# Three small-head attentions: head rows stacked by DMAs, preparation and softmax in one block, inverse sums per unit

## The chip, the cores and the metric

One Trainium2 chip, all 8 of its cores. Every core runs the same program; cores 0 to 3 hold the first of two sequences, cores 4 to 7 the second, and each core computes its whole sequence of 1024 tokens. The metric is the device time of the slowest core, in microseconds (us).

## The reference

The input is (2, 1024, 128) in f32. Eight residual branches follow each other, each on a layer norm of x:

- causal attention with 16 heads of 8 columns and rotary positions ("rope");
- a stack of six layers (windowed attention and a gated feed-forward);
- attention over all tokens with low-rank queries, keys and values ("latent", not causal, 16 heads of 8);
- the same stack of six layers again;
- causal attention without positions, 16 heads of 8 ("plain");
- experts with a top-64 choice, an attention in segments, the experts again.

What the change touches are the three attentions with 16 heads of 8 columns, in short:

```
q, k, v = project(layernorm(x))                      # rope turns q and k; latent adds biases
scores  = einsum('bhqd,bhkd->bhqk', q, k) / scale    # 16 heads, d = 8; causal mask in rope and plain
attn    = exp(scores - max) / sum(exp(scores - max))
x       = x + (attn @ v) @ W_out                     # latent adds a bias
```

## The kernel before

`small_head_attention` (from line 931) is called three times, as rope, latent and plain. x lies transposed, features on 128 partitions and 1024 tokens in the free dimension. Each call loads its constants while `layernorm` runs, and then has two blocks, each closed by a clear of its semaphores and a barrier of all engines.

**Preparation block** (`units`, `tiles`, `project`, `fill_tile`, `keep_tile`, `turned`). A unit here is the queries or the keys of 512 tokens, four units in all. TensorE projects (line 1041); VectorE turns and adds (`turned`, lines 1105 to 1124) into QK. To keep f32 accuracy in bf16 products, QK is split into three bf16 parts: ScalarE casts the high part (line 1177), VectorE makes the remainder R1 (line 1146), ScalarE casts the middle part (line 1182), VectorE makes the low part (line 1151). TensorE then stacks, for each unit and each pair of heads, six copies of parts into 48 of 64 rows (`fill_tile`, line 1058: three products with 0/1 matrices STACK), into PSUM; ScalarE and VectorE take turns in copying these 32 tiles to QS and KS (`keep_tile`, lines 1127, 1130, 1159, 1162), with ones in KS rows 48 to 50. The eight value tiles take the same way.

**Softmax block.** A unit here is 256 queries (chunk `cq`) times 4 heads (`hg`), 16 units; a step is a unit with 128 keys. A list `jobs`, worked through in one order by TensorE and VectorE, runs ahead of the steps on a ring of three PSUM banks: "max" (scores with queries on partitions, reduced by VectorE, line 1380), "turn" (TensorE transposes the four columns of negative maxima, line 1311; VectorE copies them as two bf16 parts, lines 1391 and 1393; SyncE copies these into rows 48 and 49 of QS by four DMAs, line 1414, waiting for the unit before to land). With those rows in the stack the scores of a step come out less their maximum (line 1264), ScalarE applies the exponential (line 1365), TensorE weighs the values (line 1283; column 8 of V is one, so the sum of the weights comes with the output), and ScalarE copies the unit's output to OS (line 1353). At the end of each chunk of four units come a "sums" job (line 1316), a reciprocal on VectorE (line 1395), four "share" jobs that spread the inverse sums over partitions (line 1322) with a multiplication on VectorE each (line 1398), and "out" (output product, line 1328, and the addition to x, line 1402). In causal attentions the masks of diagonal blocks are added by TensorE as products (`masked`, line 1246).

TensorE's order is written out: at step n its scores, then the jobs due before n + 0.5, at odd n the weighing of two earlier steps, then the other jobs.

Of the kernel before, what the change touches and what calls it, by code (L numbers as in the profile page):

```python
# [10 lines left out]
ALU = mybir.AluOpType  # L11
# [902 lines left out]
ROWS = len(Q_PARTS) * HD  # L914
# [6 lines left out]
def small_head_attention(nc, C, X, kind, w_d, tab_d, cols_d, brow_d, load_ahead=None):  # L921

    causal = kind != "latent"
    scale = float(np.float32(1.0) / np.sqrt(np.float32(HEADS + 64 + 64 if kind == "latent" else HD)))
    UNITS_QK = 2 * NC
    ctx = ExitStack()
    with ctx:
# [4 lines left out]
        n_tab_in = 112 if kind == "plain" else 128  # L940
# [8 lines left out]
        STACK = sb("h_stack", [P, 2, 3, HP, P], BF16)  # L949
        ONES = sb("h_ones", [P, 1])  # L950
        SUMS = sb("h_sums", [P, 4, HEADS])
        SHARE = sb("h_share", [HEADS, 4, P])
# [9 lines left out]
        NP = sb("h_np", [4, RING, 2, FT], BF16)  # L962
        E = sb("h_e", [P, EBUF, 2, 2, FT])
        OS = sb("h_os", [P, 8, FT])
        RD = sb("h_rd", [HEADS, FT])
        ON = sb("h_on", [P, 4, FT])
        PB = C.banks

        S0 = Signals(nc, "w_in tab_in zeros_done", "load_")

        def loads(sp):

            sp.dma_start(W[:, :, :], w_d.rearrange("p (n f) -> p n f", f=P)).then_inc(S0["w_in"], 16)
            sp.dma_start(COLS[:, :], cols_d[:, :]).then_inc(S0["w_in"], 16)
            sp.dma_start(BROW[:, :], brow_d[:, :]).then_inc(S0["w_in"], 16)
            if kind != "plain":
                sp.dma_start(tab[:, :, :], tab_d[:, :, :]).then_inc(S0["tab_in"], 16)
            sp.dma_start(halves[:, :, :], C.d["h_halves"][:, :, :]).then_inc(S0["tab_in"], 16)
            sp.dma_start(maskq[:, :, :], C.d["h_maskq"][:, :, :]).then_inc(S0["tab_in"], 16)
            sp.dma_start(maskk[:, :, :], C.d["h_maskk"][:, :, :]).then_inc(S0["tab_in"], 16)  # L980
            sp.dma_start(STACK[:, :, :, :, :], C.d["h_stack"][:, :, :, :, :]).then_inc(S0["tab_in"], 16)
            sp.dma_start(ONES[:, :], C.d["h_ones"][:, :]).then_inc(S0["tab_in"], 16)
            sp.dma_start(SUMS[:, :, :], C.d["h_sums"][:, :, :]).then_inc(S0["tab_in"], 16)
            sp.dma_start(SHARE[:, :, :], C.d["h_share"][:, :, :]).then_inc(S0["tab_in"], 16)
            if load_ahead:
                load_ahead(sp)
# [19 lines left out]


        units = [(which, slice(CH * c, CH * c + CH)) for which in range(2) for c in range(NC)]
        tiles = [("values", t, 0) for t in range(KT)] + [("rows", u, hp) for u in range(UNITS_QK) for hp in range(HP)]

        kept_by = [0] + [KT + HP * max(i - 2, 0) for i in range(1, UNITS_QK + 3)]

        def bank_of(x, u):
            if kind == "rope":
                return {"a": 0, "b": 2}[x] + u % 2
            if kind == "plain":
                return u % 2
            return {"a": 0, "b": 1, "c": 2 + u % 2}[x]

        S = Signals(nc, "ct_ps ct_done a_ps b_ps c_ps t1_done t2_done t3_done qk_done hi_done r1_done mid_done low_done "  # L1020
                        "tile_ps act_tile dve_tile", "prep_")

        def keep_tile(s, eng, copy, add, done):

            what, i, hp = tiles[s]
            eng.wait_ge(S["tile_ps"], s + 1)
            ps = PB[:, 4 + s % 4, :]
            if what == "values":
                copy(V[:, i, :, 0:HD], ps[:, 0:DM].rearrange("p (h d) -> p h d", d=HD)).then_inc(S[done], 1)
            else:  # L1030
                which, at = units[i]
                if which:
                    add(KS[:, hp, at], ps).then_inc(S[done], 1)
                else:
                    copy(QS[:, hp, at], ps).then_inc(S[done], 1)

        with nc.Block() as block:
            @block.tensor
            def _(pe):
                def project(x, u, w, src):  # L1040
                    nc.tensor.matmul(PB[:, bank_of(x, u), :], w, src, start=True, stop=True).then_inc(S[x + "_ps"], 1)

                def fill_tile(s):
                    what, i, hp = tiles[s]

                    if s >= 4:
                        pe.wait_ge(S["dve_tile" if s % 2 else "act_tile"], (s - 4) // 2 + 1)
                    ps = PB[:, 4 + s % 4, :]
                    if what == "values" and kind == "latent":
                        nc.tensor.matmul(ps[:, 0:DM], CT[64:P, P * i:P * i + P], W[64:P, w_v, :], start=True, stop=False)  # L1050
                        nc.tensor.matmul(ps[:, 0:DM], BROW[0:1, DM:DM + P], BROW[0:1, 0:DM], start=False, stop=True).then_inc(S["tile_ps"], 1)
                    elif what == "values":
                        nc.tensor.matmul(ps[:, 0:DM], XN[:, P * i:P * i + P], W[:, w_v, :], start=True, stop=True).then_inc(S["tile_ps"], 1)
                    else:
                        which, at = units[i]
                        pe.wait_ge(S["low_done"], i + 1)
# [3 lines left out]
                        last.then_inc(S["tile_ps"], 1)  # L1060

                pe.wait_ge(S0["w_in"], 48)
                if kind == "latent":
                    for c in range(NC):
                        nc.tensor.matmul(PB[:, 6 + c, :], W[:, w_ct, :], XN[:, CH * c:CH * c + CH],
                                         start=True, stop=True).then_inc(S["ct_ps"], 1)
                    pe.wait_ge(S["ct_done"], NC)
                for u, (which, at) in enumerate(units):
                    if kind == "latent":
                        lo = 64 * which  # L1070
                        ct = CT[lo:lo + 64, at]
                        if u >= 2:
                            pe.wait_ge(S["qk_done"], u - 1)
                        project("c", u, W[lo:lo + 64, (w_qc, w_kc)[which], :], ct)
                        wr, wrr, src = (W[0:64, w_qr, :], W[0:64, w_qrr, :], ct) if which == 0 else (W[:, w_kr, :], W[:, w_krr, :], XN[:, at])
                        if u:
                            pe.wait_ge(S["t1_done"], u)
                        project("a", u, wr, src)
                        if u:
                            pe.wait_ge(S["t2_done"], u)  # L1080
                        project("b", u, wrr, src)
                    else:
                        if u >= 2:
                            pe.wait_ge(S["qk_done"], u - 1)
                        if kind == "rope":
                            project("a", u, W[:, (w_q, w_k)[which], :], XN[:, at])
                            project("b", u, W[:, (w_qr, w_kr)[which], :], XN[:, at])
                        else:
                            project("c", u, W[:, (w_q, w_k)[which], :], XN[:, at])
                    if u == 1:  # L1090
                        for s in range(KT):
                            fill_tile(s)

                pe.wait_ge(S0["tab_in"], n_tab_in)
                for s in range(KT, len(tiles)):
                    fill_tile(s)

            @block.vector
            def _(dve):
                def turned(u):  # L1100
                    which, at = units[u]
                    cb = 3 * which
                    if kind != "plain":
                        dve.wait_ge(S["a_ps"], u + 1)
                        nc.vector.scalar_tensor_tensor(out=T1[:, u % 2, :], in0=PB[:, bank_of("a", u), :], scalar=COLS[:, cb:cb + 1],
                                                       in1=tab[:, 0, at], op0=ALU.add, op1=ALU.mult).then_inc(S["t1_done"], 1)
                        dve.wait_ge(S["b_ps"], u + 1)
                        nc.vector.scalar_tensor_tensor(out=T2[:, u % 2, :], in0=PB[:, bank_of("b", u), :], scalar=COLS[:, cb + 1:cb + 2],
                                                       in1=tab[:, 1, at], op0=ALU.add, op1=ALU.mult).then_inc(S["t2_done"], 1)
                        dve.wait_ge(S["t1_done"], u + 1)  # L1110
# [1144 lines left out]
```

## Time and profile before

| | |
|---|---|
| three timed runs | 2984.58, 2996.74, 3005.98 us; median 2996.74 |
| profiled execution | span 3003.6 us on its slowest core, core 6; no time beside the span is recorded for it |
| spans of the eight cores | 2957.3 to 3003.6 us |
| TensorE, VectorE, ScalarE, GpSimd busy | 2605.7, 2096.9, 1710.4, 1399.8 us |
| rope attention | 8.9 to 241.3 us, of which preparation 18.1 to 63.9 |
| latent attention | 1153.2 to 1456.7 us, of which preparation 1163.1 to 1224.8 |
| plain attention | 2368.7 to 2589.9 us, of which preparation 2381.4 to 2414.7 |

Busy shares over the whole span say little here, as the stages have different limits; the three attentions are 758 of the 3003.6 us. A TensorE clock of 1.00 in the profile is 2.4 GHz, 0.50 is 1.2 GHz. TensorE's instructions are pipelined, so that the durations of several overlap.

### The profile page before, as it was taken

What the parts mean: (1) busy time and instruction counts of PE and PEld (TensorE: products, weight loads), DVE (VectorE), ACT (ScalarE), POOL (GpSimd) and SP (SyncE); (2) the same over time, 40 slices, a digit from 0 to 9 for tenths busy, and PEclk for the clock granted to TensorE, in tenths of its full rate; (3) what the DMA queues carried; (4) which work ended last, traced back from release to release, by engine and by line L of the source; (5) the groups of instructions that cost most, each with busy time, mean ns of one, the idle gap of its engine ahead of it and who ended that gap; (6) DMA issues with size and microseconds to landing.
All of it is one profiled execution on the core that took longest, in us unless ns stands there. A gap on an engine that the chain in (4) does not pass through costs nothing. (4 is left out here: it accounts for less than half of the span.)

```text
span 3003.6 us, 96471 instructions; the slowest of 8 cores (2957.3 to 3003.6 us)
## 1 busy us (share of the span) xinstructions
PE 2605.7 (87%) x39794; PEld 1858.3 (62%) x39992; DVE 2096.9 (70%) x3899; ACT 1710.4 (57%) x3085; POOL 1399.8 (47%) x1526
## 2 busy tenths in 40 slices
PE   6996899999999987899689999999999689569985
PEld 3543777777777773334367777777777354347763
DVE  5764788878887862898378788878886377434545
ACT  2454677777777762465567777777776435322221
POOL 0005777777787750000387777777775000203310
PEclk8896999999999996899799999999999789777977
DMA  1003223233333221000222323333222200100000
GB/s 55 2 2 95 70 79 86 79 85 81 82 80 82 67 58 49 1 2 2 81 77 75 87 78 84 81 84 81 82 59 73 88 2 2 73 8 1 2 2 8
DMA packets 88780, 163.88 MB, mean 55 GB/s; under 512 B 20180, under 2 KB 23647, under 8 KB 86936
## 3 DMA queue, kind: packets, MB, share of 16 engines
q1 hardware_dynamic: 88344, 157.69, 18.8%
q8 instruction: 319, 5.23, 0.7%
q14 instruction: 117, 0.96, 0.1%
HBM read 56.23 MB, written 0.52 MB: 19 GB/s over the span
## 5 line engine op out<-in xcount | busy, mean ns | idle before, releaser
L712 POOL TENSOR_TENSOR f_t<-f_t 128x512 f32<-128x512 f32 x384 | 489.7, 1276 | 267.8 <-DVE f_t L579 252.7
L576 DVE TENSOR_TENSOR f_t<-banks,f_lt 128x512 f32<-128x512 f32 x384 | 262.5, 684 | 263.3 <-POOL f_lt L697 253.9
L1365 ACT ACTIVATE h_e<-banks 128x1024 f32<-128x1024 f32 (+1 forms) x288 | 274.5, 978 | 258.7 <-PE banks L1264 164.7
L726 POOL TENSOR_TENSOR f_qn<-f_t,f_rn 128x512 f32<-128x512 f32 x384 | 401.0, 1044 | 16.1
L1380 DVE TENSOR_REDUCE h_nm<-banks 128x1 f32<-128x512 f32 (+3 forms) x640 | 352.2, 600 | 53.2 <-PE banks L1246 30.7
L442 ACT ACTIVATE f_sq<-banks 128x512 f32<-128x512 f32 x384 | 227.2, 592 | 181.1 <-PE banks L282 179.8
L301 PE MATMUL banks<-c_ident,f_qn 128*128 128x128 f32 x1536 | 252.8, 288 | 32.1 <-ACT f_pt L472 15.6
L579 DVE TENSOR_TENSOR f_t<-banks,f_lt 128x512 f32<-128x512 f32 x384 | 261.4, 681 | 0.0
L588 DVE TENSOR_REDUCE f_ns<-f_sq 128x8 f32<-128x512 f32 x384 | 251.9, 656 | 0.0
L114 POOL MEMSET f_xh<- 128x1 f32 x2 | 0.2, 98 | 531.5 <-POOLq L38 531.5
L346 PEld LDWEIGHTS banks<-f_pt,f_v 64*64 64x64 f32 x12288 | 197.5, 135 | 71.2 <-issue 71.2
L319 PE MATMUL banks<-f_k,f_q 64*32 64x64 f32 x12288 | 214.9, 220 | 29.1 <-issue 2.1
L280 PE MATMUL banks<-f_wh,f_xl 128*128 128x512 f32 x384 | 210.9, 549 | 28.8 <-POOL f_wl L685 18.3
L1299 PE MATMUL banks<-h_ks,h_qs 64*128 64x512 bf16 (+3 forms) x640 | 211.0, 387 | 22.0 <-PEq L38 7.5
L704 POOL TENSOR_TENSOR f_pn<-f_pr,f_ri 128x512 f32<-128x512 f32 x192 | 200.6, 1045 | 57.7 <-DVE f_ri L616 57.2
L319 PEld LDWEIGHTS banks<-f_k,f_q 64*32 64x32 f32 x12288 | 183.5, 108 | 62.2 <-issue 62.2
L346 PE MATMUL banks<-f_pt,f_v 64*64 64x32 f32 x12288 | 218.8, 221 | 0.0
L301 PEld LDWEIGHTS banks<-c_ident,f_qn 128*128 128x128 f32 x1536 | 163.2, 142 | 67.8 <-issue 28.9
L363 PE MATMUL banks<-f_ot,f_wo 128*128 128x128 f32 x1536 | 190.6, 277 | 4.1 <-DVE f_h L641 0.8
L363 PEld LDWEIGHTS banks<-f_ot,f_wo 128*128 128x128 f32 x1536 | 179.0, 192 | 13.3 <-issue 13.1
L597 DVE TENSOR_REDUCE f_nm<-banks 128x8 f32<-128x512 f32 x192 | 132.3, 689 | 71.0 <-PE banks L319 68.3
L1264 PE MATMUL banks<-h_qs,h_ks 64*128 64x256 bf16 (+1 forms) x1152 | 171.8, 282 | 2.7 <-ACT h_e L1365 2.5
(252 smaller groups left out, 5841.1 us busy)
## 6 DMA issues: line engine op xcount, KB each, us to landing
f_v<-f_vt SPq DMA_DIRECT2D x576, 128.0 KB
f_v<-f_vt SPq DMA_DIRECT2D x384, 64.0 KB
f_wraw<-in_f_wa SPq DMA_DIRECT2D x60, 256.0 KB, 3.5
f_w<-in_f_w SPq DMA_DIRECT2D x12, 533.0 KB, 4.4
f_wo<-in_f_wo SPq DMA_DIRECT2D x12, 512.0 KB, 5.0
h_stack<-in_h_stack SPq DMA_DIRECT2D x3, 1536.0 KB, 9.1
h_qs<-h_np SPq DMA_DIRECT2D x192, 1.0 KB
f_k<-in_f_wa SPq DMA_DIRECT2D x2, 1536.0 KB, 8.0
```

Of the source, the lines that this page charges most:

```text
L301: last = nc.tensor.transpose(TURN_PS[:, P * j:P * j + P], QN[:, m % 2, P * j:P * j + P], C.ident[:, :])
L319: last = nc.tensor.matmul(S_PS[WIN * w:WIN * w + WIN, KW * hp:KW * hp + KW], Q[rows, k % 2, hp, WIN * w:WIN * w + WIN], K[rows, k % KBUF, ...
L346: last = nc.tensor.matmul(O_PS[DH * c:DH * c + DH, r, at:at + WIN], V[rows, k % 2, w, a, i, :], PT[rows, u % 2, i, WIN * w:WIN * w + WIN], ...
L363: last = nc.tensor.matmul(WO_PS, WO[:, layer % 2, b, :], OT[:, k % 2, b, :], start=(b == 0), stop=(b == HP - 1), skip_group_check=True)
L442: nc.scalar.activation(SQ[:, n % 2, :], QK_PS[n % 2], ACT.Square).then_inc(S["sq_done"], 1)
L576: nc.vector.tensor_tensor(T1[:, n % 2, :].rearrange("p (h d) -> p h d", d=DH), src, table(2 * kind), ALU.mult).then_inc(S["rot_done"], 1)
L579: nc.vector.tensor_tensor(T2[:, n % 2, :].rearrange("p (h r d) -> p h r d", r=2, d=DH // 2), turned, LT[:, k % 2, DH * (2 * kind + 1):DH * ...
L588: nc.vector.tensor_reduce(out=NS[:, g % 2, BH * half:BH * half + BH], in_=SQ[:, n % 2, :].rearrange("p (h d) -> p h d", d=DH), axis=AX, op ...
L712: nc.gpsimd.tensor_tensor(T3[:, n % 3, :], T1[:, n % 2, :], T2[:, n % 2, :], ALU.add).then_inc(S["t3_done"], 1)
L726: nc.gpsimd.tensor_tensor(QN[:, m % 2, :].rearrange("p (h d) -> p h d", d=DH), T3[:, m % 3, :].rearrange("p (h d) -> p h d", d=DH), RN[:, ...
L1365: nc.scalar.activation(E[:, n % EBUF, :, :, c0:FT], ps[:, :, :, c0:FT], ACT.Exp, scale=scale).then_inc(S["exp_done"], 1)
L1380: nc.vector.tensor_reduce(out=NM[:, u % RING, k, qt, 2 * a + j:2 * a + j + 1], in_=ps[:, 0:width(cq, qt, k)], axis=AX, op=ALU.max, negate= ...
```

## The change

- The weights' and tables' columns are put in another order (`HEAD_ROWS`), so that a row of PARTS is (half a, column d, pair of heads). Slots of the stack interleave: row 64a + 8d + slot.
- The stacking products, their evictions, STACK and ONES go. SyncE copies PARTS into QS and KS by DMA, one per slot: 6 for each of the four units, 128 pieces of 1 KB each. Rows of slots 6 and 7 are loaded from constants.
- The low part is made by GpSimd instead of VectorE. The units' order becomes queries, keys of the first 512 tokens, then of the others (latent: keys first).
- Preparation and softmax are one block. TensorE goes on to the jobs when all of QK and the values are made; the first maximum of a chunk pair waits for the units that it needs (`made0_in` to `made3_in`). Projections use more banks; values go to banks 6 and 7 and are copied by ScalarE.
- Turn: GpSimd splits the maxima into two bf16 parts, TensorE turns both in one product, ScalarE copies the 8 rows, SyncE writes them with two DMAs a unit instead of four.
- Inverse sums: per unit, TensorE spreads the sums with one 128x128 product ("share"), ScalarE takes the logarithm and then the exponential of its negative, GpSimd multiplies. "sums" and the reciprocal go. The output's PSUM bank has two halves that units alternate in.
- Diagonal masks stay products on TensorE.

The core of the diff:

```diff
-ROWS = len(Q_PARTS) * HD
+SLOTS_QK = len(Q_PARTS)
+KROWS = SLOTS_QK + 2
...
-            sp.dma_start(STACK[:, :, :, :, :], C.d["h_stack"][:, :, :, :, :]).then_inc(S0["tab_in"], 16)
+            for slot in range(SLOTS_QK, KROWS):
+                sp.dma_start(KS[slot::KROWS, :, :], C.d["h_rest"][1, :, :, :]).then_inc(S0["rest_in"], 16)
+                sp.dma_start(QS[slot::KROWS, :, :], C.d["h_rest"][0, :, :, :]).then_inc(S0["rest_in"], 16)
...
+        order = [(0, 0), (1, 0), (0, 1), (1, 1)] if causal else [(1, 0), (1, 1), (0, 0), (0, 1)]
...
-                        for part in range(3):
-                            last = nc.tensor.matmul(ps, STACK[:, which, part, hp, :], PARTS[:, which, part, at],
-                                                    start=(part == 0), stop=(part == 2))
...
+                for u, (which, c, at) in enumerate(made):
+                    dst, parts = (KS, K_PARTS) if which else (QS, Q_PARTS)
+                    for part, done in enumerate(("hi_done", "mid_done", "low_done")):
+                        sp.wait_ge(S[done], u + 1)
+                        for slot in range(SLOTS_QK):
+                            if parts[slot] == part:
+                                sp.dma_start(dst[slot::KROWS, :, at], PARTS[:, which, part, at]).then_inc(S[f"made{u}_in"], 16)
...
+        def share_step(u):
+            return ends[u] + LAG + 2
+
+        for u, (cq, hg) in enumerate(units):
+            late = [(share_step(u), "share", (u,))] + ([(share_step(u) + 4, "out", (cq,))] if hg == 3 else [])
...
-                    if kt == 0 and u:
-                        pe.wait_ge(S["os_done"], u)
+                    if kt == 0 and u >= 2:
+                        pe.wait_ge(S["os_done"], u - 1)
...
+                        if i == first_max[u] and hg == 0 and cq % 2 == 0:
+                            for v, (which, c, at) in enumerate(made):
+                                if (c == cq // 2) if causal else (cq == 0 and which == 1 or which == 0 and c == cq // 2):
+                                    pe.wait_ge(S[f"made{v}_in"], 16 * SLOTS_QK)
...
+                        pe.wait_ge(S["nl_done"], u + 1)
                         for qt in range(2):
-                            last = nc.tensor.transpose(ps[0:4, P * qt:P * qt + P], NM[:, u % RING, 0, qt, :], C.ident[:, :])
+                            last = nc.tensor.matmul(ps[0:8, P * qt:P * qt + P], NB[:, u % RING, qt, :, :, :].rearrange("p a s j -> p (a s j)"),
+                                                    C.identb[:, :], start=True, stop=True, skip_group_check=True)
...
+                        u, = args
+                        pe.wait_ge(S["os_done"], u + 1)
+                        last = nc.tensor.matmul(ps[:, 0:FT], SHARE[:, :], OS[:, u % 8, :], start=True, stop=True)
...
+                def log_sums(i):
+                    u, = jobs[i][2]
+                    act.wait_ge(S["job_ps"], i + 1)
+                    if u >= 4:
+                        act.wait_ge(S["on_done"], u - 3)
+                    nc.scalar.activation(RD[:, u % 4, :], PB[:, JOB_BANKS[i % len(JOB_BANKS)], 0:FT],
+                                         ACT.Ln).then_inc(S["kept_done"], 1)
+
+                def inverse_sums(u):
+                    act.wait_ge(S["kept_done"], taken(place["share", (u,)])[1])
+                    nc.scalar.activation(RD[:, u % 4, :], RD[:, u % 4, :], ACT.Exp, scale=-1.0).then_inc(S["rd_done"], 1)
...
+                for i in range(n_made + 1):
+                    if i < n_made:
+                        turned(i)
+                    if i:
+                        rest(i - 1)
...
+                def low(u):
+                    which, c, at = made[u]
+                    pool.wait_ge(S["mid_done"], u + 1)
+                    nc.gpsimd.tensor_tensor(PARTS[:, which, 2, at], R1[:, u % 2, :], PARTS[:, which, 1, at], ALU.subtract).then_inc(S["low_done"], 1)
+
+                def split_maxima(u):
...
+                    nc.gpsimd.tensor_copy(NB[:, u % RING, :, :, 0, :], src).then_inc(S["nh_done"], 1)
+                    pool.wait_ge(S["nh_done"], u + 1)
+                    nc.gpsimd.tensor_tensor(NB[:, u % RING, :, :, 1, :], src, NB[:, u % RING, :, :, 0, :],
+                                            ALU.subtract).then_inc(S["nl_done"], 1)
+
+                def normalise(u):
+                    pool.wait_ge(S["rd_done"], u + 1)
...
+                    nc.gpsimd.tensor_tensor(ON[:, u % 8, :], OS[:, u % 8, :], RD[:, u % 4, :], ALU.mult).then_inc(S["on_done"], 1)
```

## Rows read from the trace of the kernel before

**Rows 1.** Busy time by stage: window, length, busy PE, PEld, DVE, ACT, POOL; clock; DMA.

```profile
18.10:63.90 45.80, 34.25 (x126) 15.98 (x129) 25.38 (x40) 15.59 (x29) 0.00 (x0) 0.89 0.10 32
1163.10:1224.80 61.70, 55.25 (x154) 24.56 (x156) 28.75 (x44) 16.80 (x31) 0.00 (x0) 0.73 0.04 14
1224.80:1456.70 231.90, 210.26 (x1920) 86.52 (x1920) 186.74 (x328) 131.13 (x145) 0.00 (x0) 0.88 0.01 2
2381.40:2414.70 33.30, 27.91 (x118) 13.21 (x121) 19.82 (x32) 15.62 (x29) 0.00 (x0) 0.95 0.37 117
```

**Rows 2.** Groups of instructions, rope preparation: count, busy us, mean ns, idle before.

```profile
L1058 PE MATMUL banks<-h_parts,h_stack 128*128 128x512 bf16 x94 | 21.1, 379 | 2.3 <-DVE h_parts L1151 1.2 <-ACT h_qs L1159 1.0
L1130 DVE TENSOR_SCALAR h_ks<-banks,h_ones 128x512 bf16<-128x512 f32 x8 | 6.0, 751 | 3.8 <-PE banks L1058 3.8
```

**Rows 3.** Order of time, TensorE, rope and latent preparation: start us, us, instruction.

```profile
18.10 5.37 PE L1041 MATMUL banks<-h_xn,h_w 128*128 128x512 f32 x8 [3.05 <-PEq L38]
23.31 1.05 PE L1053 MATMUL banks<-h_w,h_xn 128*128 128x128 f32 x8
33.09 5.07 PE L1041 MATMUL banks<-h_xn,h_w 128*128 128x512 f32 x8
...
1163.08 3.75 PE L1065 MATMUL banks<-h_xn,h_w 128*128 128x512 f32 x4 [3.25 <-PEq L38]
1178.94 0.79 PE L1051 MATMUL banks<-h_brow 1*128 1x128 f32 x2
1189.73 2.07 PE L1041 MATMUL banks<-h_ct,h_w 64*128 64x512 f32 x2
```

**Rows 4.** SyncE's row copies; DMA issues with landing; busy time of one slice.

```profile
2419.79 19.50 SPq L1414 DMA_DIRECT2D h_qs<-h_np  x20
...
s_v<-in_s_pmv SPq DMA_DIRECT2D x8, 64.0 KB, 2.8
...
2392.00:2394.00 2.00, 2.00 (x11) 0.88 (x9) 1.49 (x3) 1.96 (x4) 0.00 (x0) 1.00 0.53 149
```

**Rows 5.** Groups of instructions: GpSimd over the whole span, ScalarE's output copy.

```profile
L685 POOL TENSOR_TENSOR f_wl<-f_k,f_wh 128x512 fp32r<-128x512 f32 x12 | 15.0, 1280 | 21.4 <-ACT f_wh L429 21.4
L718 POOL TENSOR_SCALAR f_rn<-f_rw 128x16 f32<-128x16 f32 x192 | 47.3, 246 | 78.6 <-ACT f_rw L451 78.6
L743 POOL TENSOR_TENSOR x<-x,f_z 128x256 f32<-128x256 f32 x8 | 5.8, 727 | 51.1 <-DVE f_z L650 51.1
...
L1353 ACT COPY h_os<-banks 128x256 f32<-128x256 f32 x16 | 5.9, 367 | 0.8 <-PE banks L1283 0.8
```

**Rows 6.** Groups of instructions of the latent softmax, VectorE and ScalarE.

```profile
L1380 DVE TENSOR_REDUCE h_nm<-banks 128x1 f32<-128x512 f32 x256 | 160.2, 679 | 14.1 <-PE banks L1299 13.5
L1365 ACT ACTIVATE h_e<-banks 128x1024 f32<-128x1024 f32 x128 | 126.9, 1024 | 87.9 <-PE banks L1264 87.6
```

**Rows 7.** Order of time, VectorE, latent softmax: the second turned-row copy of units.

```profile
1237.25 0.41 DVE L1393 TENSOR_TENSOR h_np<-banks,h_np 4x256 bf16<-4x256 f32 x1
1334.17 0.41 DVE L1393 TENSOR_TENSOR h_np<-banks,h_np 4x256 bf16<-4x256 f32 x1
1345.00 0.41 DVE L1393 TENSOR_TENSOR h_np<-banks,h_np 4x256 bf16<-4x256 f32 x1
1367.73 0.41 DVE L1393 TENSOR_TENSOR h_np<-banks,h_np 4x256 bf16<-4x256 f32 x1
1427.23 0.41 DVE L1393 TENSOR_TENSOR h_np<-banks,h_np 4x256 bf16<-4x256 f32 x1
```

**Rows 8.** Busy time by stage, as rows 1: two slices at a chunk end.

```profile
1348.00:1350.00 2.00, 0.70 (x6) 0.40 (x10) 2.00 (x3) 0.97 (x1) 0.00 (x0) 1.00 0.00 1
1350.00:1352.00 2.00, 2.00 (x21) 0.76 (x21) 0.62 (x2) 0.00 (x0) 0.00 (x0) 0.54 0.00 0
```

**Rows 9.** Order of time, ScalarE and VectorE, the latent softmax's last two steps.

```profile
1444.26 0.37 ACT L1353 COPY h_os<-banks 128x256 f32<-128x256 f32 x1 [0.76 <-PE banks L1283]
1456.17 0.48 DVE L1402 SCALAR_TENSOR_TENSOR x<-banks,h_cols,x 128x256 f32<-128x256 f32 x1 [3.93 <-PE banks L1328]
```

More of the change, by code:

```diff
@@ L1004, in small_head_attention @@
             w_out = 8
-        units = [(which, slice(CH * c, CH * c + CH)) for which in range(2) for c in range(NC)]
-        tiles = [("values", t, 0) for t in range(KT)] + [("rows", u, hp) for u in range(UNITS_QK) for hp in range(HP)]
-        kept_by = [0] + [KT + HP * max(i - 2, 0) for i in range(1, UNITS_QK + 3)]
+        order = [(0, 0), (1, 0), (0, 1), (1, 1)] if causal else [(1, 0), (1, 1), (0, 0), (0, 1)]
+        made = [(which, c, slice(CH * c, CH * c + CH)) for which, c in order]
+        n_made = len(made)
@@ L1013, in bank_of @@
         def bank_of(x, u):
[L1014 to L1035, printed above, removed]
@@ L1201, in first_col, with diagonal @@
             return max(0, P * kt - FT * cq) if causal else 0
+        def diagonal(n):
+            u, kt = steps[n]
+            return causal and P * kt >= FT * units[u][0]
         def key_pieces(cq):
             return 2 if not causal or (cq + 1) * FT > CH else 1
+        joined = [sum(key_pieces(units[v][0]) == 2 for v in range(u + 1)) for u in range(n_units)]
         def width(cq, qt, k):
@@ L1234, in small_head_attention @@
         last_max = [max(i for i, (n, what, args) in enumerate(jobs) if what == "max" and args[0] == u) for u in range(n_units)]
-        joined = [sum(key_pieces(units[v][0]) == 2 for v in range(u + 1)) for u in range(n_units)]
-        S = Signals(nc, "job_ps job_done nm_done n1_done rows_in st_done exp_done pv_done os_done", "soft_")
-        with nc.Block() as block:
+        first_max = [min(i for i, (n, what, args) in enumerate(jobs) if what == "max" and args[0] == u) for u in range(n_units)]
@@ new lines, in _ @@
+                act.wait_ge(S0["zeros_done"], 2)
+                for u in range(n_made):
+                    part(u, 0)
+                    part(u, 1)
+                    if u in (1, 2):
+                        b = u - 1
+                        act.wait_ge(S["v_ps"], b + 1)
+                        nc.scalar.copy(V[:, 4 * b:4 * b + 4, :, 0:HD],
+                                       PB[:, 6 + b, :].rearrange("p (t h d) -> p t h d", t=4, d=HD)).then_inc(S["v_done"], 1)
+                kept, i, logged = 0, 0, 0
@@ new lines, in rest @@
+                def rest(u):
+                    which, c, at = made[u]
+                    dve.wait_ge(S["hi_done"], u + 1)
+                    if u >= 2:
+                        dve.wait_ge(S["mid_done"], u - 1)
+                        dve.wait_ge(S["low_done"], u - 1)
+                    nc.vector.tensor_tensor(R1[:, u % 2, :], QK[:, u % 2, :], PARTS[:, which, 0, at], ALU.subtract).then_inc(S["r1_done"], 1)
+                dve.wait_ge(S0["cols_in"], 32)
+                if kind != "plain":
+                    dve.wait_ge(S0["tab_in"], 16)
```

452 lines of the change are left out of this document (210 added, 242 removed).

## The prediction

> **What bounds the kernel now.** I read three views, in this order. First the busy times by stage [rows 1]: each of the three small-head attentions has a preparation block (rope 45.8 us, latent 61.7, plain 33.3) and a softmax block (latent 231.9). TensorE, busy 210 us of that, and VectorE, 187, share the bound; ScalarE is busy 131, and GpSimd has nothing to do in any of these blocks. Then the groups of one preparation [rows 2]: 32 tiles of three bf16 products each fill TensorE for 21.1 us, and 32 evictions wait for them, the dearest at 0.75 us. Then the order of time inside the latent softmax [rows 7]: one unit's maxima are "turned" every 10.83 us (1334.17 to 1345.00), but 22.7 us pass to the next one, because a chunk ends there. Sixteen such rows run from 1237.25 to 1427.23: 15 intervals at 10.83 are 162.5, so 27.5 of 190.0 us belong to three chunk ends, about 9 each.
>
> A chunk end is serial: four sums products, a reciprocal on VectorE, four share products, four multiplications, all through TensorE's in-order queue. In it TensorE is busy 0.70 of 2 us, and in the next 2 us its granted clock is 0.54 [rows 8], the lower of its two levels (1.2 and 2.4 GHz); the work that follows runs at half speed.
>
> **Part 1, preparation: stacking by DMA and one block.** Removed: 96 products, 32 evictions, one barrier and the wait for the last constants. Added: 24 DMAs of 128 KB per attention on SP's queue (three slots of the high part, two of the middle, one of the low, for each of four units), 4 loads of rest rows (1 MB) for 1.5 MB of stacking matrices, and the low part moved from VectorE to GpSimd. The softmax now starts when the first two units' rows (three in latent) have landed, so I follow the chain that makes them.
>
> Rope: TensorE starts at 18.1 [rows 3]. Its first four projections take 5.4 us, the values twice 1.05, the next four 5.1; nothing makes it wait any more, so unit 2's second projection ends at 28.2. VectorE, in steps of 0.7 us like the evictions [rows 2], has that unit at 29.7 and only then makes unit 1's remainder, which stands behind it in the program: 30.4. ScalarE's cast: 31.1. GpSimd's subtraction costs 1.28 us [rows 5]: 32.4. One DMA remains. Its landing is not in this trace. Below: 1 KB row copies, four a unit, go at 3.9 us a unit [rows 4], 0.56 us of issue each, so some 1.7 us behind the last issue. Above: a 64 KB load into 16 partitions among eight takes 2.8 us. I take 2.3 and get 35 instead of 63.9: **-29 us** (-27 to -31).
>
> Latent: a pass takes 0.94 us there against 0.63 in rope [rows 3], so the clock is at its lower level, and I leave it there. From 1163.1: two products (3.75 us), six projections at the same 1.87, values 10.8 (1178.94 to 1189.73) and three projections put unit 2's last one at 1194. VectorE's addition, unit 1's remainder, unit 3's four steps and unit 2's remainder (each 0.7, and the program's order) end near 1199.9; cast, GpSimd, one issue and the landing add 4.8, some waiting 0.8: first maximum near 1205.5 instead of 1224.8: **-19** (-14 to -24, by how soon the clock rises).
>
> Plain: the chain would be through at 2393, but the expert weights (4 MB) are issued on SP just before and occupy the DMA engines until about 2393: in the slice 2392 to 2394 their share falls to 0.53 at 149 GB/s [rows 4], so 281 GB/s when busy. Twelve DMAs of 131 KB behind them take 1.57 MB / 281 = 5.6 us, landing 1.7: about 2400 instead of 2414.7: **-15** (-9 to -20).
>
> The row says 281 GB/s for a write into all partitions. The Trainium skill, SBUF — State Buffer, section on the DMA port swizzle, speaks against the change here: what counts is how many of the 16 ports the partitions reach, and partitions 8 apart reach eight. By it these twelve would take 11.2 us and plain would give -9; rope and latent, where DMAs are spread over ten microseconds, would stay. No run before shows it.
>
> Cover: SP's 24 issues at 0.4 to 0.56 us are 10 to 13 us in a window of that length, hidden except for the last; TensorE idles some 4 us before the softmax, so that starts at the lower clock, as it does now. The 16 units' row DMAs halve to two.
>
> **Part 2, the softmax's steady state.** Off VectorE per unit: the two copies of the turned rows (0.41 each [rows 7]). The maxima stay: 160.2 us for 256, 0.626 each [rows 6]; so 16 x 0.626 and the joining minimum are 10.2 us per unit in latent instead of 10.83. On GpSimd per unit: two tiny splits (between nothing and 0.25 us each; I take the 0.25 of 128x16 [rows 5]) and one multiplication (0.73). On ScalarE per unit: rows copy, logarithm, exponential, at 0.37 each if like the copy of the output (0.367), at most twice that: 1.1 us, 18 per attention on top of 131: it stays under the 190 available, but is third to saturate. On TensorE: one share product per unit, two passes of half of 0.63, so 0.6 us; the two small transposes that turn cheap are counted at nothing.
>
> New waits: the turn waits for GpSimd (minimum, two splits, hand-offs: about 1 us after the last maximum), with the next unit's maxima behind it in TensorE's queue; but today too it waits 0.63 us for its bank, one maximum behind. The share waits for ScalarE's output copy, and its bank is freed only after an exponential (0.99 us [rows 6]) that stands ahead of the logarithm, so VectorE, with two maxima in the other banks (1.25 us), may run dry for 0.2 to 0.6 us at each of the two jobs. These give back what VectorE gains: 10.2 + 0.8 = 11.0 per unit, +3 for 16 units. Bounds: 10.2 (-10) and 12.3 (+24).
>
> **Part 3, chunk ends.** The serial block is gone; of its 9 us the output product and addition (1.5) stay. -27.5 + 4.5 = **-23** in latent. Rope and plain have three chunk ends each, too; TensorE is nearer its bound there, so with the added share products I take **-18** each for body and chunk ends together (-5 to -30); latent's body is -20 (-33 to +1).
>
> **Part 4, the tail.** Today 12.0 us pass from the last output copy (1444.63) to the end of the residual (1456.65) [rows 9]. The new chain is one share, logarithm, exponential, multiplication, output product: I take 8 (6 to 12), **-4** each, -12. One clear of some 44 semaphores instead of two shorter ones at the end: +1 each, +3.
>
> **Sum.** -29 - 19 - 15 - 18 - 20 - 18 - 12 + 3 = -128. The profiled span is 3003.6 us, no other time is given for that execution; it stands 0.23% above the median of the runs, 2996.7. 3003.6 - 128 = 2875.6, and as a run like the median 2996.7 - 128 = 2868.7: **2869 us**. All terms at their good ends give about -190, at their bad ends about -60.
>
> **Rivals.** (A) The body gains nothing: the jobs' three banks, now freed by two engines, cost 1.5 to 2 us a unit, as much as the chunk ends. For it: ScalarE frees banks only between exponentials. Against: it idles 87.9 us in the latent softmax [rows 6]. Only preparation and tail remain: -63 - 12 + 3 = -72: 2925. Chance 0.17.
>
> (B) Stacking is slow: 128 pieces of 1 KB into 16 partitions move at a third of 281 GB/s, 1.4 us a DMA, the queue holds 24 x 1.4 = 34 us, and the first twelve end 17 us late, less some cover. Against: 64 KB into 16 partitions lands in 2.8 us [rows 4]. Preparation gives -20 rather than -63: 2912. Chance 0.12.
>
> (C) Slower: the clock. If the wait of the turn and of the share leave TensorE idle in every unit as the reciprocal does now [rows 8], its clock falls in every unit. A latent unit then lies between 10.83 and the 22.7 of the interval that held such a stretch [rows 7]; the middle, 16.8 less 0.8 as the serial work itself is gone, is 16, against today's average of 12.7 (190.0 / 15): +53; the causal units, shorter, half of that each: +53. +106 - 72 = +34: about 3030. It decides from 1.5 us per unit (72 / 48) beyond today's average. Against: the mean granted clock of the latent softmax is 0.88 though all 16 turns wait there already [rows 1]. Chance 0.06. The Trainium skill, TensorE: Matmul & The Clock Gate, section on a second failure mode, says the same: brief idling between groups of products that cycle through PSUM banks makes the clock swing; rows 8 agree.
>
> (D) No effect: the blocks do start earlier but another wait ends last, say the rows of the third unit or the loads at the head, and the body loses what the preparation gains: 2990. Chance 0.04.
>
> **Numbers.** The forecast has 0.61 (2815 to 2905 is its own range). 8 in 10 with the others: the low end takes the good bounds, -190, cut to -177; the high end takes in A and B: 2820 to 2935. A measurement of this kernel can tell about 1%, 30 us. Faster by more than 1% (below 2967): forecast, A and B, 0.90; within 1%: 0.05; slower: 0.05.
>
> **What would show it.** Right: no stacking products; first maxima near 35, 1205 and 2400 (less what comes before); turns in latent about 11 us apart throughout, with no gap of 20; granted clock near 1.00 in the middle of the softmax; from the last output copy to the residual about 8 us. Wrong: made rows landing more than 5 us after the last issue (B), VectorE idling before maxima by more than 1.5 us a unit (A), granted clock 0.5 spread over all units (C).

## The result, and the profile after

The changed kernel takes **2903.99 us** (median of all four runs) against 3001.15 for the kernel before; the ratio is **0.967** (95% interval 0.963 to 0.971), so the change saves 3.3%. The ratios, and the other times of whole runs here and below, are of executions in which no die was disturbed; of the changed kernel these are 2899.5, 2902.2 and 2905.8 us, 2902.2 in the middle. Forecast were 2869 us, with 2820 to 2935 as the range: the time lies inside it, 33 us above the forecast, between the forecast and rival A.

The profiled execution has a span of 2897.7 us on its slowest core, core 5 (before: 3003.6 on core 6). From the first projection to the end of the last residual the three attentions took 725.2 us before and take 614.3 now, 110.9 less; the spans differ by 105.9. The busy times by stage, preparation up to the first maximum and then the rest of the block, answer to [rows 1] (window; length, busy PE, PEld, DVE, ACT, POOL; granted clock; share and GB/s of the DMA engines). They are rope's preparation, latent's two stretches and plain's preparation:

```profile
19.15:35.75 16.60, 10.41 (x32) 5.38 (x33) 11.29 (x16) 6.48 (x11) 3.46 (x3) 0.81 0.66 157
1119.30:1155.83 36.53, 30.69 (x61) 14.53 (x62) 14.19 (x20) 8.23 (x13) 4.61 (x4) 0.59 0.39 94
1155.83:1374.21 218.38, 192.94 (x1888) 81.49 (x1888) 163.00 (x276) 143.35 (x192) 17.88 (x48) 0.92 0.02 5
2296.06:2319.95 23.89, 6.89 (x25) 3.81 (x26) 5.44 (x8) 6.86 (x11) 4.61 (x4) 0.64 1.02 261
```

The preparations take 16.6, 36.5 and 23.9 us where [rows 1] have 45.8, 61.7 and 33.3. These are the slowest core's; latent's lies between 31.9 and 36.6 on the eight cores. Latent's softmax has less VectorE work (163.0 instead of 186.7), yet it went only from 231.9 to 218.4 us. The order of time shows why. The place that matters in one unit of the latent body, TensorE with its waits in brackets:

```profile
1199.47 0.39 PE L1161 MATMUL banks<-h_ks,h_qs 64*128 64x512 bf16 x1
1200.29 0.27 PE L1169 MATMUL banks<-c_identb,h_nb 128*8 128x128 bf16 x2 [0.44 <-DVE h_nm L1376]
1200.86 0.70 PE L1174 MATMUL banks<-h_os,h_share 128*128 128x256 f32 x2 [0.30 <-DVE h_nm L1376]
1201.49 1.07 PE L1140 MATMUL banks<-h_e,h_v 128*32 128x256 f32 x16
1202.49 0.39 PE L1161 MATMUL banks<-h_ks,h_qs 64*128 64x512 bf16 x1
```

VectorE at the same place:

```profile
1199.53 1.88 DVE L1376 TENSOR_REDUCE h_nm<-banks 128x1 f32<-128x512 f32 x3
1202.92 1.29 DVE L1376 TENSOR_REDUCE h_nm<-banks 128x1 f32<-128x512 f32 x2 [1.51 <-PE banks L1161]
```

Turn (L1169), share (L1174) and weighing (L1140) stand in a row in TensorE's queue. No maximum's product comes out between 1199.47 and 1202.49, and VectorE, which had three ahead, runs dry (has nothing to reduce) for 1.51 us, once in each unit. The turned rows' copies, now on ScalarE, show what that makes of the unit and of a chunk end:

```profile
1201.02 0.35 ACT L1265 CAST h_np<-banks 8x256 bf16<-8x256 f32 x1
...
1212.70 0.34 ACT L1265 CAST h_np<-banks 8x256 bf16<-8x256 f32 x1
...
1224.37 0.34 ACT L1265 CAST h_np<-banks 8x256 bf16<-8x256 f32 x1
...
1238.25 0.35 ACT L1265 CAST h_np<-banks 8x256 bf16<-8x256 f32 x1
```

A unit takes 11.67 us (10.83 in [rows 7]), a chunk end 13.88 (22.7 there, the longest of three; the other two took 19.7 and 17.3). The granted clock stays at 1.00, the upper level, across the chunk end, where [rows 8] have 0.54 (columns as in the first fence):

```profile
1230.00:1236.00 6.00, 5.77 (x60) 3.28 (x60) 4.26 (x9) 2.85 (x4) 0.00 (x0) 1.00 0.01 3
```

From the first to the last turn latent takes 180.0 us instead of 190.0.

In plain SyncE's queue explains the short gain (its made DMAs, those that copy PARTS into QS and KS, in three stretches of the queue, and TensorE's first maximum):

```profile
2299.70 8.64 SPq L1074 DMA_DIRECT2D h_qs<-h_parts  x2
...
2307.77 3.08 SPq L1074 DMA_DIRECT2D h_qs<-h_parts  x5
2310.89 3.72 SPq L1074 DMA_DIRECT2D h_ks<-h_parts  x6
...
2319.95 0.29 PE L1161 MATMUL banks<-h_ks,h_qs 64*128 64x128 bf16 x2 [17.00 <-DMA h_ks<-h_parts]
```

The first made DMA holds SyncE for 8.0 us, the others take 0.6 each. Meanwhile the DMA engines are full (share 1.02 in the row of the stage above), with the experts' weights ahead; the last of these land at 2312.8. The last of the twelve DMAs that the first maximum needs has landed 5.2 us after its issue ended.

### The profile page after: what moved, and what is told of

Same layout as the page of the kernel before. It is cut to its first block and busy times, and to the rows that moved or that the text cites. A ratio compares the mean times of both kernels' runs of the same rounds, so it can differ in the third digit from the quotient of the medians.

```text
span 2897.7 us, 95883 instructions; the slowest of 8 cores (2855.2 to 2897.7 us)
## 1 busy us (share of the span) xinstructions
PE 2511.4 (87%) x39608; PEld 1809.6 (62%) x39608; DVE 1983.3 (68%) x3671; ACT 1723.2 (59%) x3175; POOL 1466.4 (51%) x1682
## 5 line engine op out<-in xcount | busy, mean ns | idle before, releaser
L1161 PE MATMUL banks<-h_ks,h_qs 64*128 64x512 bf16 (+3 forms) x640 | 202.7, 375 | 41.4 <-DMA h_ks<-h_parts 23.2
L363 PEld LDWEIGHTS banks<-f_ot,f_wo 128*128 128x128 f32 x1536 | 179.0, 192 | 13.2 <-issue 13.0
L436 ACT ACTIVATE f_pr<-f_sb 128x512 f32<-128x512 f32 x192 | 121.5, 633 | 87.1 <-DVE f_sb L604 85.7
L380 PE MATMUL banks<-f_xn,f_w 128*128 128x256 f32 (+1 forms) x576 | 153.4, 405 | 22.2 <-ACT f_xn L495 19.6
```

The costliest lines, as they stand in the source:

```text
L363: last = nc.tensor.matmul(WO_PS, WO[:, layer % 2, b, :], OT[:, k % 2, b, :], start=(b == 0), stop=(b == HP - 1), skip_group_check=True)
```

## The experiments

First the two places that fell short were moved, one at a time.

**Experts' loads later.** In `loads` the call goes, and it stands behind the row copies:

```diff
-            if load_ahead:
-                load_ahead(sp)
...
                     sp.dma_start(QS[row:row + 2, ...], NP[4 * a:4 * a + 4, u % RING, :]).then_inc(S["rows_in"], 16)
+                if load_ahead:
+                    load_ahead(sp)
```

> The changed kernel, but in the plain attention the nine DMAs of the experts' constants and weights (4 MB) are issued on SyncE behind the last unit's row copies instead of during the layer norm. Theory (the made DMAs wait for the experts' bytes: SyncE's first one is held 8.0 us, and the DMA engines are full from the block's start to the first maximum): SyncE then issues the twelve DMAs of the first two units in about 8 us from its first cast; first maximum about 11 to 13 us after the block's first projection instead of 23.9, the block itself starts some 2 us sooner after the layer norm, so 12 to 15 us in all (0.4 to 0.5 per cent). Rival (pieces of 1 KB into 16 partitions are slow by themselves, whatever stands ahead of them): the twelve DMAs still need 14 us or more, first maximum at 19 us or later, gain under 5 us.

Measured: 2882.8 to 2895.2 us, 18 below the changed kernel in the middle, more than the 12 to 15 expected. Plain's made DMAs and its first maximum:

```profile
2294.78 3.90 SPq L1072 DMA_DIRECT2D h_qs<-h_parts  x6
2298.72 3.73 SPq L1072 DMA_DIRECT2D h_ks<-h_parts  x6
...
2304.36 0.30 PE L1161 MATMUL banks<-h_ks,h_qs 64*128 64x128 bf16 x2 [5.14 <-DMA h_ks<-h_parts]
```

The first maximum comes 13.2 us after the block's first projection (2291.13) instead of 23.9, and the block starts 1.0 us after the layer norm's last row instead of 3.5. Together that is 13.2 of the 18 us; the rest was not taken apart. Twelve DMAs go out in 7.7 us, and the last has landed 1.8 us after its issue ended. The experts' bytes were the cause, not the strided pieces. The Trainium skill, SBUF — State Buffer, section on the DMA port swizzle, counts the ports that the partitions reach; by it the twelve would have needed 11.2 us in the forecast's working. The trace does not bear that estimate out: SyncE's issue paces them, as each lands 2.2 to 2.4 us after its issue begins, the first like the last. Where these pieces alone fill the DMA engines, in the changed kernel from 2314 to 2318, the engines move 231 GB/s, less than the 281 of the forecast and more than half of it.

**Share one and three steps later.** The weighing must now wait for the output copy itself, which the share had done for it:

```diff
-            return ends[u] + LAG + 2
+            return ends[u] + LAG + 3        # and + 5
...
-                    if kt == 0 and u >= 2:
-                        pe.wait_ge(S["os_done"], u - 1)
+                    if kt == 0 and u:
+                        pe.wait_ge(S["os_done"], u)
```

> The changed kernel, but each unit's share product is placed one step later in TensorE's order, in a step without weighing; the weighing of the next unit now waits itself for the output copy, as in the kernel before. Theory (turn and share stand side by side, so that VectorE gets no new maximum for 1.51 us in each unit, and a latent unit takes 11.67 instead of 10.83): the gap splits into two that the banks cover in part; VectorE's dry time falls below 1 us a unit, latent unit 11.0 to 11.3, latent body 6 to 10 us shorter, 12 to 25 us in all. Rival (what is added is work: 0.70 us of TensorE for the share and two banks freed by ScalarE, wherever they stand): latent unit 11.6 to 11.75, total within 4 us of the changed kernel.

> As the run before, but the share three steps later instead of one, again a step without weighing and further from the turn. Theory of the place: the same latent unit as one step later or up to 0.2 us shorter (10.9 to 11.3), as the three banks have recovered by then. Rival of the work: 11.6 to 11.75. If only one of the two moves helps, it is the neighbour of the turn that counts rather than the weighing behind it.

Measured, one step: 2881.1 and 2882.7 us, about 20 less than the changed kernel; latent unit 11.20, body 171.8 instead of 180.0. VectorE's dry time splits as the theory of the place said, into 0.44 and 0.61, together just above the 1 us expected:

```profile
1190.22 2.48 DVE L1376 TENSOR_REDUCE h_nm<-banks 128x1 f32<-128x512 f32 x4 [0.44 <-PE banks L1161]
...
1193.31 5.68 DVE L1376 TENSOR_REDUCE h_nm<-banks 128x1 f32<-128x512 f32 x9 [0.61 <-PE banks L1161]
```

Three steps: 2869.1 to 2879.4 us, about 30 less; units 11.0 to 11.2, body 170.6. The rival (work, wherever it stands) is out. Only part of the price can be moved away: about 0.6 us per share stays.

**Without the inverse sums.** No share job, no logarithm and exponential of sums; GpSimd multiplies OS by itself, so the outputs are not normalised. The weighing waits for the output copy itself, as above.

> The changed kernel without the inverse sums: no share product, no logarithm, no exponential of its negative; GpSimd multiplies each unit's output by itself, so the outputs are not normalised. Everything else, the turn by GpSimd, TensorE and ScalarE too, stays. It prices the share in the body. If the share is what lengthens the unit: latent unit 10.4 to 10.9 (VectorE's own work is 10.1). If the turn's new way (split on GpSimd, copy on ScalarE) is what costs: 11.3 or more stays. Tail some 1.5 us shorter in each attention; total 12 to 40 us below the changed kernel by the first, under 12 by the second.

Measured: 2855.3 and 2858.2 us, 45 less, a little more than expected. Unit 10.60 us, and VectorE's dry time falls to the turn's own:

```profile
1192.75 8.17 DVE L1373 TENSOR_REDUCE h_nm<-banks 128x1 f32<-128x512 f32 x13 [0.44 <-PE banks L1161]
```

So the share costs 1.07 us in a unit (11.67 - 10.60) and the turn's new way 0.44.

**The turned rows' copy back on VectorE.**

```diff
-        by_vector = [what in ("max", "out") for n, what, args in jobs]
+        by_vector = [what in ("max", "out", "turn") for n, what, args in jobs]
...
+                    elif what == "turn":
+                        nc.vector.tensor_copy(NP[:, u % RING, :], ps[0:8, 0:FT]).then_inc(S["job_done"], 1)
```

> The changed kernel, but the copy of the turned rows is given back to VectorE (one copy of 8 rows, 0.4 us, where ScalarE had it); GpSimd's split and the single turn product stay. Theory (VectorE runs dry because TensorE's queue has turn, share and weighing in a row with only three banks ahead): the copy fits into the dry 1.51 us, latent unit 11.6 to 11.8, total within 5 us of the changed kernel. Rival (the job banks are freed too late, as ScalarE copies only between exponentials of 1 us): latent unit 11.0 to 11.3, 15 to 25 us shorter in all.

Measured: 2901.9 and 2902.1 us, as the changed kernel; unit 11.68. The copy sits in the dry time, 0.40 of copy and 1.19 of idling instead of 1.51:

```profile
1200.51 0.40 DVE L1384 CAST h_np<-banks 8x256 bf16<-8x256 f32 x1
1202.10 8.17 DVE L1374 TENSOR_REDUCE h_nm<-banks 128x1 f32<-128x512 f32 x13 [1.19 <-PE banks L1161]
```

So the turn's bank, freed by ScalarE, is not what costs. The share's bank stays with ScalarE in this run. In the changed kernel the logarithm has freed it at 1201.98, before TensorE, behind the weighing, comes to the next maximum at 1202.49:

```profile
1201.60 0.38 ACT L1272 ACTIVATE h_rd<-banks 128x256 f32<-128x256 f32 x1 [0.23 <-PE banks L1174]
```

Rival A's mechanism, banks freed late by ScalarE, shows at neither.

**The four shares of a chunk together**, behind its last unit, which undoes "per unit" alone (the weighing waits for the output copy itself here too):

```diff
-            return ends[u] + LAG + 2
+            return ends[u - u % 4 + 3] + LAG + 2
```

> The changed kernel, but the four share products of a chunk stand together behind its last unit, as in the kernel before; logarithm, exponential and GpSimd's multiplication stay with each. It undoes the change's 'per unit' alone. If the gain at the chunk ends comes from the serial reciprocal on VectorE being gone, the sum over a chunk stays: in latent three units of 10.5 to 10.9 and one of 16 to 18.5, 48 to 52 us for the four (changed kernel 48.9, before 52.2 to 55.2), clock still 1.00 in the middle of the body, total within 8 us. If it comes from spreading the shares over the units, the chunk end takes 20 us or more, the clock falls there, and the total is 15 to 30 us longer.

Measured: 2902.8 and 2909.6 us, ratio to the kernel before 0.966 (0.962 to 0.970). In latent three units of 10.61 and one of 16.03 make 47.9 us, one less than the changed kernel's 48.9. The block at the chunk end is short:

```profile
1220.22 0.27 PE L1169 MATMUL banks<-c_identb,h_nb 128*8 128x128 bf16 x2 [0.44 <-DVE h_nm L1376]
1220.79 2.16 PE L1174 MATMUL banks<-h_os,h_share 128*128 128x256 f32 x8 [0.30 <-DVE h_nm L1376]
1222.88 1.07 PE L1140 MATMUL banks<-h_e,h_v 128*32 128x256 f32 x16
```

The granted clock is 1.00 there too. The whole latent body takes 175.8 us instead of 180.0; against that rope's takes 130 to 132 instead of 129, and the three tails 8 to 10 us instead of 5.5 to 7 (from the start of the last output copy to the end of the residual). The total is no clean price, as in the profile cores 0 and 1 ran plain's body at a granted clock of 0.81 (143.3 us on core 0, 131.4 to 132.3 on cores 2 to 7).

Spreading the inverse sums over units gains nothing in all where the change puts them. What is left to have shortened the chunk ends is that reciprocal and multiplications no longer stand between TensorE's products on VectorE; no run puts these back, so this is argued, not shown.

**The preparation in another order.** Remainders early, values last; ScalarE copies the values behind all its casts:

```diff
-                for i in range(n_made + 1):
-                    if i < n_made:
-                        turned(i)
-                    if i:
-                        rest(i - 1)
+                turned(0); turned(1); rest(0); rest(1)
+                for i in range(2, n_made):
+                    turned(i)
+                    rest(i)
...
-                    if u == 1:
+                    if u == n_made - 1:        # the values
```

> The changed kernel with the preparation in another order: VectorE makes the second unit's remainder straight after the first's, and each later unit's straight behind its own sum, instead of one unit late; TensorE makes the value tiles after all projections instead of after the second unit's. Theory (in latent the third unit's rows are late because their projections stand behind the values, 9.9 us on TensorE, and because SyncE still holds the second unit's last parts, whose remainder was made only at 1145.64): first maximum in latent 27 to 31 us after the block's start instead of 36.5; rope stays at 16 to 17, since SyncE issues twelve DMAs of 0.62 us in a row there; plain stays at 23 to 24 behind the experts' bytes. Total 5 to 9 us below the changed kernel. Rival (the landing of strided rows sets the start, not their making): latent stays at 35 or more, total within 2 us.

Measured: 2895.0 to 2899.1 us, ratio to the kernel before 0.963 (0.9605 to 0.9655). Latent's first maximum comes 25.6 us after the start instead of 36.5 (22.9 to 25.7 on the eight cores, 31.9 to 36.6 before), better than expected. In the changed kernel the second unit's remainder waits behind the third unit's sums, 9.88 us of them for the values, and SyncE, which works in order, issues the third unit's rows late (VectorE's rows, then the end of the wait on TensorE):

```profile
1141.49 0.75 DVE L1327 SCALAR_TENSOR_TENSOR h_t<-banks,h_cols,h_tab 128x512 f32<-128x512 f32 x1 [9.88 <-PE banks L1087]
...
1145.64 0.68 DVE L1355 TENSOR_TENSOR h_r<-h_qk,h_parts 128x512 f32<-128x512 f32 x1
...
1155.83 1.01 PE L1161 MATMUL banks<-h_ks,h_qs 64*128 64x512 bf16 x3 [5.84 <-DMA h_qs<-h_parts]
```

In rope the expectation missed: the first maximum moved out by 2 to 5 us on seven of eight cores, as it waits for the value copies behind all of ScalarE's casts:

```profile
40.02 0.30 PE L1161 MATMUL banks<-h_ks,h_qs 64*128 64x128 bf16 x2 [8.73 <-ACT h_v L1292]
```

Plain stayed at 24.2. The total shows 4 of latent's 11 us: beside rope's loss, plain's body ran at a granted clock of 0.81 on cores 0 to 3 in the profile (141.3 us on core 0 instead of 129.3).

**All together, then the order in latent alone.**

> All that helped together: experts' loads behind the row copies, share three steps later, the preparation's other order with the values last. If the gains add: loads 14, share 20 to 28, order 5 to 8, so about 40 to 50 us below the changed kernel, 2850 to 2865 us. Rival (a busier TensorE is granted less clock: with the share three steps later the plain body ran at 0.81 on cores 0, 3 and others): each stage gets shorter where the clock is 1.00, but the slowest core's span falls by only 20 to 35 us, 2868 to 2885.

> The best kernel so far, but the other order of the preparation (remainders early, values last) in latent alone. In rope TensorE had then waited for the two value copies, which ScalarE makes behind all its casts: first maximum 18.0 us after the block's start, against 16.6 in the changed kernel. Expected: rope 16.5 to 17, plain 12.5 to 13.5 instead of 14.1, latent 23 to 26 as before; 2 to 3 us in all, which the timing can hardly tell; so 2843 to 2855 us. If the values' place costs nothing in rope, 18 us stay.

Measured: with everything 2843.1 to 2872.8 us, ratio to the kernel before **0.9485** (0.944 to 0.953); with the new order in latent alone 2848.3 to 2849.2 us, **0.9456** (0.9415 to 0.950). The gains add: singly 18, 30 and 4 us, together 51. The totals of the two kernels cannot be told apart. Rope's first maximum, as the median of eight cores, is 17.0 us after the start in the changed kernel, 19.0 with everything and 17.05 with the order in latent alone; on the slowest core, the one of the expectation, it is 17.9, not 16.5 to 17. Plain's is 12.3.

**The turn moved too** (on the kernel of the order in latent alone, `TURN_BEHIND` 5 and 4 instead of 3):

> As the run before, but the turn stands behind five maxima of the next unit instead of three, so that it falls into a step without weighing. Theory of the place: TensorE's queue no longer has turn and weighing in a row, the 0.44 us for which VectorE ran dry there is covered; latent unit 10.6 to 11.0 instead of 11.0 to 11.2, 5 to 12 us in all. Rival (TensorE itself bounds now: with the share three steps later it is busy 0.94 of the body): unit stays at 11.0 to 11.2, total within 3 us. The rows go to the queues one step later and still have five steps to land; if they are late, the first scores of a unit wait and the unit is longer than 11.3.

> As the run before, with the turn behind four maxima: right behind the weighing and the maximum that follows it. Theory of the place: as TensorE has just done 1.07 us of weighing, VectorE has used up what was ahead, and the turn lengthens the dry time: latent unit 11.1 to 11.4. If only the distance from the split on GpSimd counts, it lies between three and five.

Measured: 2858.4 and 2860.3 us with five, 2851.9 and 2853.0 with four (ratio 0.947, 0.941 to 0.952). With five the latent unit is 11.75, longer than either theory said, and not because rows came late: no scores wait for them in the trace. The turn's 0.44 was in part a cover: without it the weighing waits 0.51 for the output copy. And at the weighing behind the turn's new place VectorE runs dry once more, so that a unit has 0.39, 0.60 and 0.61 us of dry time instead of 0.44 and 0.60:

```profile
1204.15 1.07 PE L1140 MATMUL banks<-h_e,h_v 128*32 128x256 f32 x16 [0.51 <-ACT h_os L1258]
...
1205.57 2.48 DVE L1384 TENSOR_REDUCE h_nm<-banks 128x1 f32<-128x512 f32 x4 [0.39 <-PE banks L1161]
1208.66 2.48 DVE L1384 TENSOR_REDUCE h_nm<-banks 128x1 f32<-128x512 f32 x4 [0.60 <-PE banks L1161]
1211.75 3.18 DVE L1384 TENSOR_REDUCE h_nm<-banks 128x1 f32<-128x512 f32 x5 [0.61 <-PE banks L1161]
```

The theory of the place holds for the share and failed for the turn; of the three places tried, three maxima behind is the best. With four the unit is 11.37, inside the expectation, but not for its reason: VectorE's dry time (0.39 and 0.60) is no longer than with three, and the weighing has the same wait of 0.51 for the output copy.

## Why the prediction was right, and where it missed

- **Preparation, -63 forecast, -63.8 measured**, but not by equal parts: that the sum fits is luck.
  - Rope: 45.8 to 16.6, -29.2 against -29, and this too by two errors that cancel. GpSimd's subtraction for the second unit was through 12.8 us after the first projection (14.3 forecast); SyncE, issuing without a pause, and the landing then took 3.8 us (2.3 forecast).
  - Latent: -25.2 against -19, past its good end of -24. I had left the clock at its lower level, but the granted clock was 0.98 from 1124.5 to 1131.0, and what stands before the values took 10.2 us instead of 15.0. The other order shows 11 more.
  - Plain: -9.4 against -15, near its bad end. SyncE was held by the first made DMA to 11.7 us after the block's start, and up to there the forecast had counted the experts' bytes (11.6). The step that missed is what comes behind: twelve DMAs at 281 GB/s in 5.6 us, landed 1.7 later. The issues took 6.9 us and the last landing 5.2 more, with the experts' last bytes still among them and the DMA engines full. The first experiment gives these back.
- **Steady state, the mis-sized term.** I put 0.2 to 0.6 us at each of the two jobs, 0.8 together, and got 11.0 per latent unit; VectorE ran dry for 1.51, and the unit is 11.67. Over 16 units that is 13.4 us more than before instead of 3. The mechanism was named, but I priced the two jobs as if apart. By their due times they come at the same step, with the weighing of two steps behind them; moving the share off gives 0.5 to 0.7 us per unit back, and 0.6 stay.
- **Chunk ends.** Of about 9 us each I left 1.5; 2.2 are left (13.88 - 11.67). The clock's part of the loss is gone, as forecast, but "per unit" is not the reason, as with a chunk's shares together it is gone too.
- **Body and chunk ends together**, from the first to the last turn: rope 144.2 to 128.7 (-15.5, forecast -18), latent -10.0 (-20), plain 141.5 to 129.3 (-12.2, forecast -18). The forecast's terms reach from the first maximum to the last output copy; counted like that they are -12.6, -8.0 and -8.9, since from the last turn to the last copy each attention now takes some 3 us more, which was not taken apart.
- **Tail.** From the end of the last output copy to the end of the residual 6.6 us in latent and plain and 5.1 in rope, 12 before; forecast 8:

```profile
1367.22 0.37 ACT L1258 COPY h_os<-banks 128x256 f32<-128x256 f32 x1 [0.76 <-PE banks L1140]
...
1367.74 0.67 PE L1174 MATMUL banks<-h_os,h_share 128*128 128x256 f32 x2 [0.58 <-ACT h_os L1258]
...
1369.36 0.72 POOL L1414 TENSOR_TENSOR h_on<-h_os,h_rd 128x256 f32<-128x256 f32 x1 [4.83 <-ACT h_rd L1277]
...
1373.73 0.48 DVE L1385 SCALAR_TENSOR_TENSOR x<-banks,h_cols,x 128x256 f32<-128x256 f32 x1 [27.40 <-PE banks L1180]
```

- **The sum.** 131 us were forecast inside the attentions and 110.9 found: preparation -63.8 (-63), body and chunk ends -29.5 (-56), tails -17.6 (-12). Outside them the span grew by 5 where I had put 3; what stands behind those 5 was not taken apart. My bounds were added up wrongly, too: the good ends give -183 and the bad ends -56, not -190 and -60.
- **The rivals.** A's price, 1.5 to 2 us a unit, is met by VectorE's dry 1.51, but the chunk ends and its lighter work gave back more than that; its cause (banks freed by two engines) fell with the copy on VectorE. B: in rope and latent the rows land 1.8 to 2.5 us behind the last issue, and a DMA goes out every 0.6 us, not every 1.4. In plain they land 5.2 us behind it, over the 5 that were to show B; without the experts' loads ahead these are 1.8, so the sign was there and the cause was not. C: TensorE does wait in every unit, 0.44 and 0.30 us, and its granted clock is 1.00 in the middle of all three bodies on all eight cores. The Trainium skill, TensorE: Matmul & The Clock Gate, section on a second failure mode, has the clock swing where groups of products that cycle through PSUM banks leave short idling; waits of this size do not show it here. D: the preparation's gain stayed.

## What to carry to other kernels

A job put into a queue written out by hand costs by its neighbours as well as by its length: look which jobs fall due at the same step, and count how many results the consumer still has ahead. A DMA that is cheap to issue can hold the issuing engine when large loads stand in front of it, so loads for a later stage belong behind the small transfers that a stage waits for. When a serial block is dissolved, test separately whether it was its place or its content that cost.

## What the runs showed of the hardware

With the share three steps later, half of the cores (2, 3, 6 and 7; the expectation of the combined kernel names core 0, which had 1.00) ran plain's body at a granted clock of 0.81, between the two levels and the same in slice after slice of 2 us. Here are cores 3 and 4 of one run (columns as in the first fence):

```profile
2375.00:2405.00 30.00, 29.25 (x338) 16.14 (x333) 21.50 (x40) 16.97 (x25) 2.23 (x6) 0.81 0.01 2
2375.00:2405.00 30.00, 28.21 (x388) 15.79 (x389) 25.50 (x46) 21.75 (x34) 3.65 (x9) 1.00 0.01 2
```

Units are about a tenth longer there (12.06 instead of 10.92). I had put this down to a busier TensorE, as the rival of the combined kernel; but the kernel with only the preparation's order changed has it too, with the changed kernel's own body, and the combined kernels, with the same share, do not. In the profiles it is seen in four more runs, always on both cores of a pair: in rope on cores 0 and 1 with the share one step later, in plain on cores 6 and 7 without the inverse sums, on cores 0 to 3 with the preparation's other order, and on cores 0 and 1 with a chunk's shares together. What sets it stays open.
